# Cross attention of a decoder layer: the value products of four heads issued in turns

### What is the reference?

```python
scores = jnp.einsum('bhsd,bhnd->bhsn', Q, K) / SCALE
k = min(TOP_K, N)
topk_scores, topk_indices = jax.lax.top_k(scores, k)
sparse_weights = jax.nn.softmax(topk_scores, axis=-1)
sel_V = jnp.take_along_axis(V[:, :, None, :, :], topk_indices[..., None], axis=3)
context = jnp.einsum('bhsk,bhskd->bhsd', sparse_weights, sel_V)
```

### What does the change do?

`attend` takes the heads in fours. Within four heads it issues the first chunk of each, then the second chunk of each, then the third, where it had issued all the chunks of one head before the next. The number, shapes and operands of the matmuls are the same, and for each head the chunks are still added in the order 0, 1, 2. For `self_pv`, with one chunk per head, the order is the same as before.

```diff
             def attend(dst, heads, chunks):
 
 
-                for h in heads:
-                    row, col = QUAD * (h % QUADS), T * (h // QUADS)
-                    pairs = chunks(h)
-                    for n, (values, weights) in enumerate(pairs):
-                        last = nc.tensor.matmul(dst[row:row + QUAD, col:col + T], values, weights,
-                                                start=(n == 0), stop=(n == len(pairs) - 1))
+                for first in range(heads[0], heads[-1] + 1, QUADS):
+                    pairs = [chunks(h) for h in range(first, first + QUADS)]
+                    col = T * (first // QUADS)
+                    for n in range(len(pairs[0])):
+                        for q in range(QUADS):
+                            values, weights = pairs[q][n]
+                            last = nc.tensor.matmul(dst[QUAD * q:QUAD * q + QUAD, col:col + T], values, weights,
+                                                    start=(n == 0), stop=(n == len(pairs[0]) - 1))
                 return last
```

### What did one profiled run look like?

How to read it: one execution, slowest core, us unless ns; L and a number is a source line. 1 busy time by engine, 2 the same in 40 slices (tenths; PEclk the granted TensorE clock), 3 DMA queues, 4 the chain that set the end, 5 groups by cost and what they waited for, 6 DMA issues and landing times.

```text
span 1191.7 us, 25011 instructions
## 1 busy us (share of the span) xinstructions
PE 1087.3 (91%) x8452; PEld 885.8 (74%) x8452; DVE 1027.3 (86%) x3175; ACT 802.7 (67%) x1982; POOL 460.8 (39%) x710
## 2 busy tenths in 40 slices
PE   2667789999999999999999999999999999998797
PEld 2445568888878787878878787787878778777685
DVE  0199999999999999999999999999999999999410
ACT  1244478686777768686878768686878678675642
POOL 3022233434352624444352524344353525334223
PEclk8867799999999999999999999999999999999898
DMA  3033001010101000010101000010101010000000
GB/s 112 24 157 149 14 4 28 4 31 2 32 2 30 5 9 26 6 30 6 30 1 29 6 24 12 5 30 5 30 2 31 4 29 6 6 3 6 1 5 4
DMA packets 23678, 27.95 MB, mean 23 GB/s; under 512 B 14488, under 2 KB 20352, under 8 KB 23296
## 3 DMA queue, kind: packets, MB, share of 16 engines
q1 hardware_dynamic: 22240, 16.63, 5.1%
q10 hardware_dynamic: 1312, 9.73, 2.0%
HBM read 20.83 MB, written 1.84 MB: 19 GB/s over the span
## 4 chain that ended last, share of the span: by engine, by line
PE 68%; ACT 15%; DVE 9%; issue 5%; SPq 1%; DMA 1%; POOL 1%; ACTq 0%; POOLq 0%; DVEq 0%
PE y_ps L837 18%; PE g L765 14%; PE z_ps L765 10%; PE t_ps L823 7%; PE s_ps L765 6%; PE z_ps L849 6%; DVE topn L647 3%; DVE left L655 3%; ACT e_all L427 2%; PE g L807 2%; ACT hid L463 2%; ACT e_left L419 2%; ACT L582 2%; ACT L579 2%; DVE left L651 1%
## 5 line engine op out<-in xcount | busy, mean ns | idle before, releaser
L655 DVE MATCH_REPLACE8 left<-topn,left 128x375 f32<-128x375 f32 x672 | 353.5, 533 | 0.0
L647 DVE MAX8 topn<-left 128x8 f32<-128x375 f32 x672 | 344.6, 541 | 3.8
L331 POOL TENSOR_TENSOR e_all<-e_all,e_left 128x375 f32<-128x375 f32 x224 | 216.5, 988 | 110.4 <-ACT e_left L419 110.4
L837 PE MATMUL y_ps<-ew_s,hid 128*112 128x256 f32 x1024 | 238.9, 383 | 0.0
L837 PEld LDWEIGHTS y_ps<-ew_s,hid 128*112 128x112 f32 x1024 | 175.9, 178 | 39.7 <-issue 5.2
L402 ACT ACTIVATE pT<-t_ps 125x384 f32<-125x384 f32 x224 | 112.8, 504 | 124.8 <-PE t_ps L823 123.2
L324 POOL TENSOR_TENSOR nmax<-top,minus_one 128x2 f32<-128x2 f32 x112 | 21.4, 191 | 364.1 <-DVE top L641 362.4
L823 PEld LDWEIGHTS t_ps<-ident,e_all 128*125 128x125 f32 x672 | 99.1, 194 | 71.1 <-issue 61.1
L350 POOL TENSOR_TENSOR hid<-hid,gate_bc 128x448 f32<-128x448 f32 x128 | 141.3, 1139 | 27.5 <-ACT gate_bc L402 27.5
L641 DVE MAX8 top<-s_ps 128x8 f32<-128x375 f32 x224 | 114.4, 547 | 36.6 <-PE s_ps L765 34.1
L823 PE MATMUL t_ps<-ident,e_all 128*125 128x128 f32 x672 | 125.6, 297 | 18.5 <-ACT pT L402 17.2
(11 more groups left out here) (128 smaller groups left out, 1494.4 us busy)
## 6 DMA issues: line engine op xcount, KB each, us to landing
ew_s<-in_ew ACTq DMA_DIRECT2D x2, 4096.0 KB
ctxT_s<-in_ctxT SPq DMA_DIRECT2D x16, 375.0 KB, 3.4
qd_self<-qk_s SPq DMA_DIRECT2D x128, 14.0 KB, 1.8
qd<-attT SPq DMA_DIRECT2D x128, 14.0 KB, 1.8
x<-in_x SPq DMA_DIRECT2D x16, 112.0 KB, 2.3
x0T<-in_xT SPq DMA_DIRECT2D x16, 112.0 KB, 2.1
out_x<-xo SPq DMA_DIRECT2D x16, 112.0 KB, 1.9
wqkv_s<-in_wqkv SPq DMA_DIRECT2D x1, 768.0 KB, 5.0
```

The source lines that it names most:

```text
L331: nc.gpsimd.tensor_tensor(e_all[p][:, j, :], e_all[p][:, j, :], e_left[:, j, :], ALU.subtract)\
L647: found[j] = step(nc.vector.max(topn[:, j, :], left[p][:, j, :]))
L655: ins = nc.vector.match_replace(left[p][:, j, :], topn[:, j, :], left[p][:, j, :], LOWEST)
L837: last = nc.tensor.matmul(y_ps[0:T, 0:D], hid[:, e, c, :], ew2_s[:, e, c, :], start=False, stop=(e == NE - 1 and c == HC - 1))
```

### How fast was the old version?

| what | value |
|---|---|
| time, median of 3 runs | 1197.64 us (1197.51 to 1197.73) |
| the profiled execution's own time | 1193.48 us |
| its span | 1191.7 us |
| TensorE matmul busy | 1087.3 us (91%) |
| VectorE busy | 1027.3 us (86%) |
| ScalarE busy | 802.7 us (67%) |
| GpSimd busy | 460.8 us (39%) |
| mean granted TensorE clock | 0.961 of full speed |
| share of the chain that ended last | PE 68%, ACT 15%, DVE 9%, issue 5% |

### What happened to the run time?

New time over old: 0.9887, so faster.

| what | before | after |
|---|---|---|
| time, median of 4 runs | 1197.58 us | 1183.9 us (1183.34 to 1184.85) |
| ratio | | 0.9887, 95% interval 0.9869 to 0.9904 |
| the profiled execution's own time, its span | 1193.48 us, 1191.7 us | 1183.85 us, 1182.1 us |

A forecast was written before the change was run, and what follows sets the result against it. TensorE was taken as the limit with VectorE close behind (busy 65.24 and 64.07 of 66.60 us per iteration). A gain of 1.2 us per iteration over 16 sequences is 19 us: 1197.6 less 19, about 1179 us, range 1173 to 1191 us.

The forecast's parts named there:

- The cause of the gain: Cross attention's value products: neighbours in different partition groups take 56 ns each, 48 matmuls 2.70 us in place of 4.38 us.
- The prediction's rival: Value products: the sample is quick because it does not accumulate, order matters nothing; no change, within 0.2%, chance 0.09.
- The size of TensorE's gain: Cross attention's value products: TensorE gains 1.68 us per iteration, 0.69 us in the first piece, 0.99 us in the second.
- What VectorE lets through: VectorE's three waits for scores, 1.44 us per iteration, cap the gain; 1.2 us taken, as first products may stay slow.
- Multiplying it by 16 sequences: Whole kernel: 1.2 us per iteration over 16 sequences gives 19 us, 1197.6 us down to about 1179 us.
- The slower side: Value products: returning to an open accumulation costs more, all at 113 ns, 1.0 us per iteration, about 1214 us; chance 0.04.

The follow-up runs named there:

- the changed one's second trace: The changed kernel run again with nothing altered, as a comparison on the next run's chip: 1186.22 us, ratio 0.9888; its profiled execution took 1187.23 us.

### Why was the prediction right, and where it was off?

It forecast 1179 us, within 1173 to 1191 us, and 1183.9 us was measured, down from 1197.6 us. The gain is 13.7 us where 19 us were forecast. The value products of the cross attention come in two pieces in each iteration: 12 matmuls for heads 0 to 3, the first piece, and 36 for the other twelve heads, the second.

**The cause of the gain: right.** The prediction took the self attention's value products, whose neighbours already wrote different partition groups at 56 ns each, as a sample for the cross attention's, which took 84 to 113 ns. The runs show that the order of the groups is the cause. When the self attention's 16 products were reordered so that four neighbours at a time wrote one group, they went from 0.90 to 2.13 us, with nothing accumulated in either order. The prediction's rival, no change because the sample was quick only for lack of accumulation, falls: the twelve products of the first piece take 1.36 us in the old order even if nothing is accumulated. With the chunks of two heads in turns in place of four the kernel took 1181.5 us, and the two pieces 0.92 and 2.10 us.

What the numbers roughly fit is this: one group works through its matmuls at 0.19 us each, four groups work side by side, and instructions come in order, so that a further matmul for a group that is full holds up those for idle groups. In turns all four are kept busy: 48 ns per matmul, a quarter of 0.19 us. That each group has room for one that waits was argued from these sizes, and not shown; nor do the runs tell apart whether the 0.19 us are those of the matmul alone or those of the matmul with its weight load. The Trainium skill, page "TensorE: Matmul & The Clock Gate", Part 3 on packing small matmuls, says that matmuls in different tiles of the array run at the same time, and that the start partition of an output picks its column tile. It also says that matmuls keep their program order in start and end. The traces agree with the first: 48 ns per matmul in turns, 190 ns within one group. The order in start and end fits them as the reason for the hold-up.

**The size of TensorE's gain: a little low.** 1.68 us per iteration were computed, 1.88 us were measured: the first piece fell from 1.35 to 0.71 us, the second from 3.11 to 1.87 us.

**What VectorE lets through: right in kind, a little low.** The prediction let only VectorE's waits for scores pass, 1.44 us, and took 1.2 us of it, allowing for slow first products. Undisturbed iterations went from 66.6 to 65.24 us, 1.36 us. VectorE now waits for scores only once in an iteration, for 0.33 us; it is busy for 63.9 of 65.24 us.

**Multiplying it by 16 sequences: this step failed.** It took TensorE's lead as free of cost. Thirteen full iterations at 1.4 us should have given some 18 us; in the profiled execution 11.3 us of them were given back. The forecast came as near as it did partly by luck: 1.2 us per iteration was too little and no loss was counted, and the two errors pull opposite ways. With 1.36 us per iteration it would have been 1176 us. TensorE now reaches the scores of the self attention, behind the second piece, before the DMA copies of the queries that they read have landed. In the kernel before it came to them 6.61 us behind the start of the first piece; where it waits now, the copies let it start 5.1 to 6.2 us behind. It waited for them in 6 of the 13 iterations, up to 1.30 us, where the kernel before never did in a full iteration. After two of these pauses, of 1.30 and 0.95 us, the granted clock fell from 2.4 to 1.2 GHz; these iterations took 70.92 and 69.04 us. With those scores and the second group of gate products moved behind the next cross scores, so that TensorE waits neither for the copies nor for the bank of the gate products, the kernel took 1177.1 us against 1186.2 us for the changed kernel on the same chip, with undisturbed iterations of the same 65.24 us.

**The slower side did not come.** It was that a return to an open accumulation after three others costs more; in turns the first piece took 59 ns per matmul and the second 52 ns, against 56 ns in the sample.

The main cause of the measured outcome, then: keeping four partition groups at work shortens the value products by 1.88 us per iteration, and VectorE lets 1.36 us of it through. Pauses at a DMA that had been hidden until then, with the clock dips behind some of them, take a part of that back. On the chip where all three were timed, the kernel before took 1198.3 us, the changed one 1186.2 us, and the one without these pauses 1177.1 us: 21 us won, 9 us of them given back.

What stays open is when a pause costs the clock. In the profiles of the changed kernel dips stand behind waits for the copies of 0.49, 0.95, 1.17, 1.30 and 1.59 us, and none behind others of 0.18, 0.41, 0.80, 0.91, 1.14 and 1.24 us. With the self scores moved alone, 13 pauses of 0.92 to 1.04 us had two dips; with the same move in the kernel before, 13 pauses of 0.64 us had one. A pause of 1.30 us for ScalarE near the end, which the kernels share, was followed by a dip in the kernel before and in the result's trace of the changed one, but not in the changed one's second trace, nor in that of the kernel with the pauses taken away. The pause of 0.79 us for the transposes, which comes in every full iteration, had none. The length alone does not decide it. The kernel before also varies from 1193 to 1206 us between runs without such a pause in the trace at hand; that wasn't explained.

### What carries over to other kernels?

Where matmuls write 32 partitions each, let neighbours write different partition groups, and carry one group's accumulation in turns with the others'. Turns of two heads were nearly as good as turns of four here, with the pairs changing so that all four groups shared the work. When an engine gets ahead, look up what it will reach sooner, DMA copies above all, and ask how much slack they had; the slack here was less than the gain in 6 of 13 iterations. A reordered wait is to be filled with independent work on both of its sides, or it turns up again elsewhere.

### What did the runs show of the hardware that had not been expected?

- Matmuls of 125 rows, 32 columns of weights and 112 columns of data in float32 cost 0.19 us for each further one in a row within one partition group, and 48 ns each in turns across four groups. Nine in a row in one group made a piece of 36 take 5.96 us, against 1.87 us in turns.
- A pause of TensorE of 0.49 us was once followed by half clock (at 400 us in the second profile of the changed kernel), and one of 1.24 us was not. A wait for the copies with a dip behind it made its iteration 2.3 to 6.0 us longer, in five cases; without a dip a wait of 0.80 us made it 0.4 us longer and one of 1.14 us 0.75 us.
- Whether the chunks of a head add to one another made no difference to the time: the same twelve matmuls in the same order took 1.35 us accumulating and 1.36 us with each chunk starting its own sum.
